# Second attention of a four-layer network: its output regrouped through DRAM and transposed a group later

### Which function is being tuned?

```python
def _L1_attn_ref(x, W_qkv, b_qkv):
    NUM_HEADS = 16
    B, D, N = x.shape
    H = NUM_HEADS
    p = N // H
    qkv = (x @ W_qkv + b_qkv).reshape(B, D, 3, H, p).transpose(2, 0, 3, 1, 4)
    q, k, v = (qkv[0], qkv[1], qkv[2])
    scores = jax.nn.softmax(jnp.einsum('bhip,bhjp->bhij', q, k), axis=-1)
    out = jnp.einsum('bhij,bhjp->bhip', scores, v)
    return out.reshape(B, D, N)
...
    x = x + _L1_attn_ref(xn, ...) + _L1_ffn_ref(xn, ...)
```

### What was edited?

`on` is written by DMA to a DRAM scratch tensor in the order head, token, channel, and read back as rows of 128 into a new SBUF tile `rows`; two transposes on TensorE then turn one sequence's rows. This is done in steps 2 and 5 of the next group; the first group runs ahead of the loop and the last group's output comes behind it. `mix`, its mask, its multiplications and the 128 small matmuls of each group are gone, and GpSimd has no loop in this stage. VectorE waits for the DMA out of `on` before it overwrites that half. The attentions with `project=True` keep their order.

```diff
@@ attn8_stage
-            mix, mix_sel, mix_mask = s.sb("mix", [128, 2, HEADS, 128]), s.sb("mix_sel", [128, 8]), s.sb("mix_mask", [128, 128])
-            (mix_ready, mix_ready1) = s.sems("mix_ready mix_ready1")
-            n_load += 2
+            rows = s.sb("rows", [128, 2, 2, D])
+            spill = nc.dram_tensor(f"{name}_spill", (NG, 2, HEADS * SEQ * 8), F32).ap()
+            (spilled, gathered) = s.sems("spilled gathered")
...
-        turn_out_at = 6 if project else 7
...
+        out_slots = {2: 0, 5: 1} if not project else {6: 0}
+        start = 0 if project else 1
+
+        def pipeline(engine, body):
+
+            if not project:
+                body(0, True)
+            with engine.Fori(start, NG) as g:
+                body(g, False)
... sync
+            def regroup(g, first):
+                for b in range(2):
+                    n = HEADS * SEQ * 8
+                    off = (2 * g + b) * n if isinstance(g, int) else sp.snap((2 * g + b) * n)
+                    flat = spill.rearrange("g b n -> (g b n)")[bass.ds(off, n)]
+                    by_head = flat.rearrange("(h t p d) -> t p h d", h=HEADS, t=2, d=8)
+                    sp.wait_ge(on_ready, START + g * 8 + 4 * b + 4)
+                    for t in range(2):
+                        sp.dma_start(by_head[t], on[:, b, t, :].rearrange("p (h d) -> p h d", h=HEADS)).then_inc(spilled, 16)
+                    sp.wait_ge(spilled, START + 32 * (2 * g + b + 1))
+                    if not first:
+                        sp.wait_ge(ot_done, START + 2 * g + b - 1)
+                    sp.dma_start(rows[:, b, :, :], flat.rearrange("(t p c) -> p t c", t=2, p=128)).then_inc(gathered, 16)
... tensor
-                if u == turn_out_at + 1:
-                    pe.wait_ge(x_added if not project else ot_ready, START + g * 2 + 1)
+                if u - 1 in out_slots and not first:
+                    if project:
+                        pe.wait_ge(ot_ready, START + g * 2 + 1)
+                    else:
+                        pe.wait_ge(x_added, START + (g - 1) * 2 + out_slots[u - 1] + 1)
...
-                    for t in range(2):
-                        if b == 1 and t == 1:
-                            pe.wait_ge(mix_ready1, START + g + 1)
-                        else:
-                            pe.wait_ge(mix_ready, START + g * 3 + 2 * b + t + 1)
-                        for h in range(HEADS):
-                            at = 256 + h * 16 + t * 8
-                            mm = pe.matmul(m_ps[:, at:at + 8], mix[:, t, h, :], mix_sel[:, :], start=True, stop=True)
-                    mm.then_inc(ot_done, 1)
+                    pe.wait_ge(gathered, START + 16 * (2 * g + b + 1))
+                    for t in range(2):
+                        mm = pe.transpose(m_ps[:, 256 + t * 128:384 + t * 128], rows[:, b, t, :], ident[:, :])
+                mm.then_inc(ot_done, 1)
...
-                    if u == turn_out_at:
-                        turn_out(g, 0)
+                    if u in out_slots and not first:
+                        pe.wait_ge(q2_ready, START + g * 8 + u + 1)
+                        turn_out(g if project else g - 1, out_slots[u])
...
-                turn_out(g, 1)
...
+            pipeline(pe, group)
+            if not project:
+                for b in range(2):
+                    pe.wait_ge(q2_ready, START + NG * 8)
+                    pe.wait_ge(x_added, START + (NG - 1) * 2 + b)
+                    turn_out(NG - 1, b)
... gpsimd
-                if not project:
-                    for b in range(2):
-                        pool.wait_ge(on_ready, START + g * 8 + 4 * b + 4)
-                        pool.wait_ge(ot_done, START + g * 2 + b)
-                        for t in range(2 - b):
-                            pool.tensor_tensor(*mixed(b, t), ALU.mult).then_inc(mix_ready, 1)
... vector
+                if not project and not first and a == 0:
+                    ve.wait_ge(spilled, START + 32 * (2 * (g - 1) + b + 1))
...
-                    if u == turn_out_at:
-                        keep_out(g, 0)
-                normalise(g, 7)
-                if not project:
-
-                    ve.wait_ge(on_ready, START + g * 8 + 8)
-                    ve.tensor_tensor(*mixed(1, 1), ALU.mult).then_inc(mix_ready1, 1)
-                keep_out(g, 1)
+                    if u in out_slots and not first:
+                        keep_out(g if project else g - 1, out_slots[u])
+                normalise(g, 7, first)
...
+            pipeline(ve, group)
+            if not project:
+                keep_out(NG - 1, 0)
+                keep_out(NG - 1, 1)
```

More of the change, by code:

```diff
@@ L225, in _ @@
                 sp.dma_start(wob[:, :], W["wob"]).then_inc(loaded, 16)
-            if not project:
-                sp.dma_start(mix_sel[:, :], W["mix_sel"]).then_inc(loaded, 16)
-                sp.dma_start(mix_mask[:, :], W["mix_mask"]).then_inc(loaded, 16)
             if W.get("lora"):
@@ L241, in _ @@
             sp.wait_ge(loaded, START + 16 * n_load)
+            def regroup(g, first):
[12 more added lines that the diff above has]
+            if not project:
+                pipeline(sp, regroup)
+                sp.wait_ge(gathered, START + 32 * NG)
         @block.tensor
@@ L285, in turn_values, with turn_max @@
                 mm.then_inc(toks_done, 1)
-            def turn_max(g, u):
+            def turn_max(g, u, first):
                 pe.wait_ge(mpad_ready, START + g * 8 + u + 1)
@@ L313, in turn_out @@
             def turn_out(g, b):
-                pe.wait_ge(q2_ready, START + g * 8 + (turn_out_at + 1 if b == 0 else 8))
-                if b == 1:
-                    pe.wait_ge(x_added if not project else ot_ready, START + g * 2 + 1)
                 if project:
@@ L321, in turn_out, with group @@
                         mm = pe.transpose(m_ps[:, 256 + t * 128:384 + t * 128], on[:, b, t, :], ident[:, :])
-                    mm.then_inc(ot_done, 1)
                 else:
+                    pe.wait_ge(gathered, START + 16 * (2 * g + b + 1))
                     for t in range(2):
-                        if b == 1 and t == 1:
-                            pe.wait_ge(mix_ready1, START + g + 1)
-                        else:
-                            pe.wait_ge(mix_ready, START + g * 3 + 2 * b + t + 1)
-                        for h in range(HEADS):
-                            at = 256 + h * 16 + t * 8
-                            mm = pe.matmul(m_ps[:, at:at + 8], mix[:, t, h, :], mix_sel[:, :], start=True, stop=True)
-                    mm.then_inc(ot_done, 1)
-            with pe.Fori(0, NG) as g:
+                        mm = pe.transpose(m_ps[:, 256 + t * 128:384 + t * 128], rows[:, b, t, :], ident[:, :])
+                mm.then_inc(ot_done, 1)
+            def group(g, first):
                 pe.wait_ge(xs_ready, START + g + 1)
@@ L351, in _ @@
                         pe.matmul(s_ps[:, bank + 1, :], wr[:, a, :], xs[:, :], start=True, stop=True).then_inc(rot_done, 1)
-                pe.wait_ge(x_added if not project else ot_ready, START + g * 2)
+                if project:
+                    pe.wait_ge(ot_ready, START + g * 2)
                 for t in range(4):
@@ L356, in _ @@
                 scores(g, 0)
-                turn_max(g, 0)
+                turn_max(g, 0, first)
                 for u in range(9):
@@ L371, in _ @@
                     if u < 7:
-                        turn_max(g, u + 1)
-                turn_out(g, 1)
+                        turn_max(g, u + 1, first)
                 if project:
+                    pe.wait_ge(q2_ready, START + g * 8 + 8)
+                    pe.wait_ge(ot_ready, START + g * 2 + 1)
+                    turn_out(g, 1)
                     pe.wait_ge(ot_ready, START + g * 2 + 2)
                     pe.matmul(st_ps[:, 0, :], wo[:, :], ot[:, :], start=True, stop=True).then_inc(y_done, 1)
+            pipeline(pe, group)
[4 more added lines that the diff above has]
+                    turn_out(NG - 1, b)
         @block.scalar
@@ L423, in _ @@
             pool.memset(v[:, :, :, 8:16], 1.0).then_inc(zeroed, 1)
-            if not rope and project:
+            if not rope:
                 return
@@ L474, in split, with normalise @@
                                             ALU.add, ALU.add).then_inc(qk_ready, 1)
-            def normalise(g, u):
+            def normalise(g, u, first):
                 b, a = divmod(u, 4)
                 ve.wait_ge(toks_done, START + g * 8 + u + 1)
+                if not project and not first and a == 0:
+                    ve.wait_ge(spilled, START + 32 * (2 * (g - 1) + b + 1))
                 toks = o_toks.rearrange("p (t j c) -> p t j c", t=2, j=4)
@@ L494, in keep_out, with group @@
                     ve.tensor_tensor(xa, xa, m_ps[:, 256:512], ALU.add).then_inc(x_added, 1)
-            with ve.Fori(0, NG) as g:
+            def group(g, first):
                 for i in range(8):
@@ L533, in _ @@
```

(17 more changed lines are left out.)

### Where does the old version spend its time?

How to read it: one execution, slowest core, us unless ns; L and a number is a source line. 1 busy time by engine, 2 the same in 40 slices (tenths; PEclk the granted TensorE clock), 3 DMA queues, 4 the chain that set the end, 5 groups by cost and what they waited for, 6 DMA issues and landing times. The chain is left out here.

```text
span 7926.6 us, 245448 instructions
## 1 busy us (share of the span) xinstructions
PE 6645.9 (84%) x104074; PEld 3957.7 (50%) x104074; DVE 4195.6 (53%) x6555; ACT 3136.5 (40%) x5611; POOL 1481.7 (19%) x1195
## 2 busy tenths in 40 slices
PE   7997997777699889979988997998899677598676
PEld 3444664444466456636645663665566222255222
DVE  3443112544466556637645663665566377244677
ACT  4554333222344434444443444444344355222333
POOL 1322000111233123313312330331233000000111
PEclk9998998666799989989998998999899878799777
DMA  0000000000022112202211220221122000000000
GB/s 24 0 0 21 0 0 4 0 0 0 25 60 63 33 47 64 63 23 58 65 33 47 64 61 24 59 61 38 47 61 63 10 0 0 21 0 0 8 0 11
DMA packets 415674, 229.41 MB, mean 29 GB/s; under 512 B 35097, under 2 KB 408481, under 8 KB 414761
## 3 DMA queue, kind: packets, MB, share of 16 engines
q1 hardware_dynamic: 415536, 227.35, 11.4%
HBM read 33.43 MB, written 2.10 MB: 4 GB/s over the span
## 5 line engine op out<-in xcount | busy, mean ns | idle before, releaser
L1635 DVE TENSOR_TENSOR ffn_mn<-ffn_s_ps,ffn_tab 128x1024 f32<-128x1024 f32 x768 | 888.0, 1218 | 279.5 <-ACT ffn_sq L1496 279.5
L1602 POOL TENSOR_TENSOR ffn_qr<-ffn_mn 128x512 f32<-128x512 f32 x384 | 479.8, 1271 | 2302.5 <-PE ffn_s_ps L1335 2266.3
L1301 PE MATMUL ffn_s_ps<-ffn_xs,ffn_wp 128*128 (+1 forms) x1536 | 767.8, 646 | 122.9 <-ACT ffn_xs L1483 63.9
L1335 PE MATMUL ffn_s_ps<-ffn_kr,ffn_qr 32*32 32x64 f32 x49152 | 604.8, 230 | 64.4 <-issue 64.3
L1502 ACT ACTIVATE ffn_ot<-ffn_st_ps 128x512 f32<-128x512 f32 x384 | 210.9, 595 | 1099.8 <-PE ffn_st_ps L1358 1099.8
L389 ACT ACTIVATE attn_e<-attn_st_ps 128x512 f32<-128x512 f32 x768 | 416.8, 594 | 518.1 <-PE attn_st_ps L309 515.4
L1335 PEld LDWEIGHTS ffn_s_ps<-ffn_kr,ffn_qr 32*32 32x32 f32 x49152 | 542.8, 105 | 136.2 <-issue 114.9
L1653 DVE TENSOR_REDUCE ffn_mx<-ffn_s_ps 128x16 f32<-128x1024 f32 x192 | 235.2, 1225 | 589.4 <-PE ffn_s_ps L1335 589.4
L1301 PEld LDWEIGHTS ffn_s_ps<-ffn_xs,ffn_wp 128*128 128x128 f32 x1536 | 297.4, 204 | 499.9 <-issue 464.6
L1496 ACT ACTIVATE ffn_sq<-ffn_s_ps 128x1024 f32<-128x1024 f32 x384 | 393.0, 1026 | 323.2 <-PE ffn_s_ps L1301 323.0
L992 PE MATMUL ffn_h_ps<-ffn_xs,ffn_w 128*128 128x512 f32 x1024 | 484.7, 621 | 33.2 <-ACT ffn_xs L1033 24.8
(11 more groups left out here) (263 smaller groups left out, 11589.1 us busy)
## 6 DMA issues: line engine op xcount, KB each, us to landing
ffn_vw<-ffn_vs SPq DMA_DIRECT2D x1152, 130.0 KB
ffn_vw<-ffn_vs SPq DMA_DIRECT2D x384, 65.0 KB
ffn_vw<-ffn_vs SPq DMA_DIRECT2D x384, 32.5 KB
ffn_wp<-f_wp SPq DMA_DIRECT2D x25, 384.0 KB, 3.1
ffn_w<-f_w SPq DMA_DIRECT2D x3, 2048.0 KB
ffn_wm<-f_wm SPq DMA_DIRECT2D x6, 580.5 KB, 3.7
ffn_wo<-f_wo SPq DMA_DIRECT2D x24, 128.0 KB, 2.0
x_res<-x_t SPq DMA_DIRECT2D x1, 2048.0 KB
```

Of the source, the lines that this page charges most:

```text
L1301: mm = pe.matmul(s_ps[:, 2 * a + z, :], w_qk[:, a, z, :], xs[:, at_group(g)], start=True, stop=True)
L1335: mm = pe.matmul(s_ps[32 * i:32 * i + 32, j, at:at + 64], qr[rows, z, b * SEQ + 32 * w:b * SEQ + 32 * w + 32], kr[rows, z, b, 32 * w:32 * ...
L1602: add = pool.tensor_tensor(dst, two(mn[:, a, 0, z, :]), two(mn[:, a, 1, 1 - z, :]), ALU.add)
L1635: op = ve.tensor_tensor(both(mn[:, a, k, :, :]), both(s_ps[:, 2 * a:2 * a + 2, :]), tab[:, a, k, :, :].unsqueeze(2).to_broadcast([128, 2, ...
```

### How long did it take before?

| what | value |
|---|---|
| median of 3 runs | 7923.15 us |
| the profiled execution, its time | 7928.43 us |
| its span | 7926.6 us |
| TensorE matmuls busy | 6645.9 us, 84% |
| VectorE busy | 4195.6 us, 53% |
| ScalarE busy | 3136.5 us, 40% |
| GpSimd busy | 1481.7 us, 19% |
| mean granted TensorE clock | 0.886 |
| stretch 1760.6 to 1851.3 us, about one group of the second attention | TensorE busy 66.47 of 90.70 us, granted clock 0.65 |

### Did it help?

Change in run time: -4.2%.

| what | before | after |
|---|---|---|
| median | 7923.07 us | 7594.31 us (4 runs, 7588.69 to 7606.93) |
| ratio, 95% interval | | 0.9584, 0.9572 to 0.9596 |
| profiled execution: its time / its span | 7928.43 / 7926.6 us | 7588.69 / 7586.7 us |
| the stage of the second attention | 736.6 us | 417.3 us |
| a group in it (mean) | 90.3 us | 49.0 us |

What follows compares the result with a forecast made beforehand. The prediction took the second attention to be bound by a serial chain in each of its eight groups, not a full engine. Sum: 7923 − 338 (groups) + 20 (last trip through DRAM) = 7605 us, range 7575 to 7670.

Steps and rivals of the forecast that it cites:

- The bound: Second attention: a serial chain in each of eight groups, 90.3 us, with 13.82 us twice, 7.27 us and 6.33 us removed.
- The group after: Second attention's loop after the change: about 48 us a group, from the third attention's 51.2 us, less 4, plus 1 us.
- The saving by groups: Second attention's eight groups: 8 × (90.3 − 48) = 338 us saved.
- The end: End of the second attention: the last sequence's trip through DRAM stays exposed, an estimated 20 us.
- The DMA price: Regrouping DMAs: 4096 pieces of 32 bytes a sequence, 9 us at 35 ns each, 18 us at twice that; hidden to 75 ns.
- a DMA-bound group: Second attention at 100 ns a piece: group near 60 us, kernel about 7700 us.

### Why was the prediction right?

The main cause of the 329 us is that TensorE no longer works through 128 matmuls of 8 columns (as the trace counts them) in each of the stage's eight groups of two sequences. Taking them alone out of the kernel before shortened the stage by 221.5 of 736.6 us and brought the kernel to 7712.5 us. The masked multiplications are second: taking them alone out gave 121.1 us and 7812.9 us. The delay by a group is what keeps the DMA trip off the path: with the outputs back in their own group, the kernel took 7635.4 us against 7594.3 us.

- **The bound.** The prediction read the stage as a serial chain, from a group time of 90.3 us and three pieces on it: twice 13.82 us of matmuls, 7.27 us of waiting for the masked tensor, 6.33 us behind VectorE's slow split. Runs that took them away or put them back bear this out: without masking, which removes both waits together, a group took 75.2 us, without the small matmuls 62.4 us, and the changed kernel with the small matmuls put back 79.1 us instead of 49.0 us. The traces before and after divide the 41.3 us that a group lost into 26.1 us of small matmuls, 10.6 us of TensorE's time without a matmul, and 4.6 us by which its other matmuls took less time, at a granted clock of 0.83 instead of 0.64.
- **The group after.** It was forecast at about 48 us, from the third attention's 51.2 us. Five of the six distances between second additions are 47.9 to 49.2 us, but one is 52.7 us (1540.71 to 1593.43), at a granted clock of 0.74 where the others have 0.83 to 0.86; the mean is 49.0 us. The saving by groups is 8 × (90.3 − 49.0) = 330 us instead of 338 us.
- **The end.** The last sequence's trip through DRAM, which nothing hides, was put at 20 us; it takes 8.1 us. The stage has 736.6 − 8 × 90.3 = 14 us outside its groups before and 417.3 − 8 × 49.0 = 25 us after, so this term cost 11 us. The two misses cancel by luck: 338 − 20 = 318 us forecast, 330 − 11 = 319 us measured in the stage.
- **The DMA price.** This step was mis-sized most. The prediction charged 35 ns for a piece of 32 bytes, the mean of packets of some 547 bytes, hence 9 to 18 us for a sequence, and put a DMA-bound group at 100 ns a piece. Measured by writing everything six times, a piece costs 11 ns of an engine's time, which for 2048 pieces over 16 engines is 1.4 us, close to the 1.35 us that each of the queued DMAs took; a DMA of 2048 pieces lands 3.8 us after its issue (median of 32) and the read-back 2.1 us after its own. Even twelve writes for a sequence left a group at 49.7 us. The error did no harm, as either price is hidden.
- **What the prediction left out.** It did not separate the matmuls' number from their clock. From 1757.6 to 1805.4 us of the kernel before, the stretch with both rounds of small matmuls, the granted clock is 0.50, 1.2 GHz. With the masking taken out of the kernel before, the first 28 of a first sequence's round ran at 115 ns each and later ones at 216 ns. An estimate from these two prices: 128 at full clock would take 14.7 us, against 27.6 us. In no run here did the clock stay at 2.4 GHz through them, so this price was never had, and the sum rightly used 13.82 us. Nor did the prediction price the work beside them: with the small matmuls put back into the changed kernel, 6.7 of the 30.1 us added to a group were not theirs, and the other matmuls were busy for 8.7 us more at a clock of 0.62 instead of 0.83. The Trainium skill, "TensorE: Matmul & The Clock Gate", section "What's actually happening", has the clock at one of two levels by how busy TensorE has recently been. The two levels are what these rows show, but the fall came while the matmul row was busy for 3.23 of 3.23 us, so here it is the measurement that decides.

Outside the stage the profiled executions differ by another 339.9 − 319.3 = 20.6 us, by the medians some 10 us. The stage starts 3.1 us later after the change; between its end and the third attention's first group, in code that is the same, the trace after is 24.0 us shorter (2082.3 to 6327.6 us against 1766.1 to 5987.5 us). Over the eight kernels' profiled executions the time outside the stage was 7187 to 7192 us in the kernel before, without masking, without small matmuls and with them put back into the changed kernel, and 7165 to 7176 us in the other four. One profile of each, where one kernel's runs differ by up to 25 us, doesn't tell whether that follows the edits. What sets it stays open; no run tried it.

### What carries over to other kernels?

Read the row of a helper that looks cheap per instruction by its count: 64 matmuls of 8 columns cost 13.8 us where a pair of full transposes costs 0.4 us, and the work around them runs at a lower clock too. A regrouping that no engine's access pattern can do is worth a trip through DRAM if something else can run meanwhile; here 7 us, hidden, replaced 41 us of a group. Price small DMA pieces by pieces of their own size, not by the mean packet of other transfers, and ask for the slack first: in the loop the rows had landed 26 us or more before TensorE wanted them, so a threefold error in the price changed nothing.
